# A selective-scan kernel: softplus of one batch in the prologue, of the next behind the first batch's scan

### What is the reference?

```python
x = silu(conv(hidden @ in_proj.T) + conv_b)              # per batch: 256 channels x 256 steps
dt_low, Bm, Cm = split(x_proj @ x, [8, 24])
dt = softplus(dt_proj @ dt_low + dt_proj_b)
A = -exp(A_log)                                          # 256 channels x 16 states
def step(state, inp):
    d, b, c, u = inp
    state = state * exp(d[..., None] * A) + (d * u)[..., None] * b[:, None, :]
    return state, einsum('bdn,bn->bd', state, c)
_, ys = scan(step, 0, (dt, B, C, u))
y = (ys + D * x) * silu(z)
```

### What was edited?

Before, the prologue's Exp, Ln, Relu and DVE's series cover batches 0 and 1 in one tile of 128x1024. Now they cover batch 0 alone (128x512). For batch 1 ScalarE still does Exp, Ln and Relu in the prologue, into the buffers that the convolution's taps have left. The rest, the series, the choice between series and logarithm, dt and w, DVE does in a new function between the eight units of batch 0 and the take of its y. ScalarE waits for that dt ahead of the decay of the ninth unit, GpSimd for that w ahead of the ninth unit's product with B.

```diff
+        e1, s1, f1 = taps[0], taps[1], taps[2].bitcast(I32)
 # ScalarE, prologue
-            act.activation(e0, s0, ACT.Exp, scale=-1.0).then_inc(S("exp_ready"), 1)
+            act.activation(e0[:, 0, :], s0[:, 0, :], ACT.Exp, scale=-1.0).then_inc(S("exp_ready"), 1)
+            act.wait_ge(S("conv_added"), 1)
+            act.activation(e1, s0[:, 1, :], ACT.Exp, scale=-1.0).then_inc(S("exp1_ready"), 1)
             act.wait_ge(S("exp_ready"), 1)
-            act.activation(wh[0], e0, ACT.Ln, bias=consts[:, 1:2])
+            act.activation(wh[0][:, 0, :], e0[:, 0, :], ACT.Ln, bias=consts[:, 1:2])
             act.wait_ge(S("vaug_ones"), 1)
-            act.activation(f0.bitcast(F32), e0, ACT.Relu, scale=-1.0, bias=small_c[:, :]).then_inc(S("ln_ready"), 1)
+            act.activation(f0[:, 0, :].bitcast(F32), e0[:, 0, :], ACT.Relu, scale=-1.0, bias=small_c[:, :])\
+               .then_inc(S("ln_ready"), 1)
+            act.wait_ge(S("exp1_ready"), 1)
+            act.activation(wh[0][:, 1, :], e1, ACT.Ln, bias=consts[:, 1:2])
+            act.activation(f1.bitcast(F32), e1, ACT.Relu, scale=-1.0, bias=small_c[:, :]).then_inc(S("ln1_ready"), 1)
 # ScalarE, decay(i)
+                if i == PAIRS:
+                    act.wait_ge(S("dt1_ready"), 1)
 # GpSimd, feed(i)
+                if i == PAIRS:
+                    pool.wait_ge(S("w1_ready"), 1)
 # DVE, prologue
-            e, s = e0, s0
+            e, s, dt0 = e0[:, 0, :], s0[:, 0, :], dth[0][:, 0, :]
...
-            link(v.copy_predicated(wh[0], f0, s))
-            link(v.tensor_tensor(dth[0], dth[0], wh[0], ALU.add))
-            v.tensor_tensor(wh[0], dth[0], uh[0], ALU.mult).then_inc(S("w_ready"), 1)
+            link(v.copy_predicated(wh[0][:, 0, :], f0[:, 0, :], s))
+            link(v.tensor_tensor(dt0, dt0, wh[0][:, 0, :], ALU.add))
+            v.tensor_tensor(wh[0][:, 0, :], dt0, uh[0][:, 0, :], ALU.mult).then_inc(S("w_ready"), 1)
+            v.wait_ge(S("exp1_ready"), 1)
 # DVE, new
+            def second_softplus():
+                dt1, w1 = dth[0][:, 1, :], wh[0][:, 1, :]
+                v.wait_ge(S("exp1_ready"), 1)
+                link(v.tensor_scalar(s1, e1, 0.2, None, ALU.mult))
+                link(v.scalar_tensor_tensor(s1, s1, -0.25, e1, ALU.add, ALU.mult))
+                link(v.scalar_tensor_tensor(s1, s1, 1.0 / 3.0, e1, ALU.add, ALU.mult))
+                link(v.scalar_tensor_tensor(s1, s1, -0.5, e1, ALU.add, ALU.mult))
+                link(v.scalar_tensor_tensor(s1, s1, 1.0, e1, ALU.add, ALU.mult))
+                v.wait_ge(S("ln1_ready"), 1)
+                link(v.copy_predicated(w1, f1, s1))
+                v.tensor_tensor(dt1, dt1, w1, ALU.add).then_inc(S("dt1_ready"), 1)
+                v.wait_ge(S("dt1_ready"), 1)
+                v.tensor_tensor(w1, dt1, uh[0][:, 1, :], ALU.mult).then_inc(S("w1_ready"), 1)
             for i in range(PAIRS):
                 unit(i)
+            second_softplus()
             take_y(0)
             first_norm(0)
             unit(PAIRS)
```

### What does the profiler show before the change?

One profiled execution on the slowest core, in us unless ns is written; L12 is line 12 of the kernel. 1 busy time (PEld: TensorE's weight loads), 2 busy tenths in 40 slices (PEclk: granted clock), 3 DMA queues, 4 the chain that ended last, 5 costly groups with the idle time before them and its releaser, 6 DMA issues. The chain is left out here.

```text
span 511.7 us, 7897 instructions
## 1 busy us (share of the span) xinstructions
PE 456.3 (89%) x2808; PEld 288.2 (56%) x2808; DVE 367.1 (72%) x664; ACT 271.0 (53%) x520; POOL 202.7 (40%) x234
## 2 busy tenths in 40 slices
PE   4749999899999999999959999999999879988895
PEld 1313356468666776778646455556664446454553
DVE  4799888996999899467755687777647674566522
ACT  3998975465556654331105567767564414333363
POOL 3436955999669745605631280111120011201010
PEclk9879979999999999999996999999999999999999
DMA  8737632554263327856766145450008600290011
GB/s 254 200 115 239 181 106 69 145 167 135 69 187 104 104 72 219 276 143 116 183 122 80 46 111 96 95 95 3 3 24 143 83 3 4 69 168 13 3 44 41
DMA packets 64610, 55.36 MB, mean 108 GB/s; under 512 B 5952, under 2 KB 53296, under 8 KB 64560
## 3 DMA queue, kind: packets, MB, share of 16 engines
q1 hardware_dynamic: 63708, 54.84, 44.3%
q10 hardware_dynamic: 864, 0.03, 0.1%
HBM read 45.48 MB, written 9.08 MB: 107 GB/s over the span
## 5 line engine op out<-in xcount | busy, mean ns | idle before, releaser
L1709 DVE TENSOR_REDUCE mx<-psum 128x2 f32<-128x512 f32 (+1 forms) x192 | 116.7, 642 | 48.8 <-PE psum L702 29.4
L1372 ACT ACTIVATE area<-psum 128x1024 f32<-128x1024 f32 x96 | 90.7, 952 | 73.4 <-PE psum L953 38.8
L1439 POOL TENSOR_TENSOR area<-area 128x1024 f32<-128x1024 f32 x31 | 74.0, 2390 | 41.6 <-DVE psum L1624 26.6
L660 PE MATMUL psum<-xnT,area 128*128 128x256 f32 x352 | 83.3, 385 | 1.1 <-DVE area L1758 1.1
L660 PEld LDWEIGHTS psum<-xnT,area 128*128 128x128 f32 x352 | 66.6, 193 | 17.5 <-issue 7.7
L1624 DVE TENSOR_TENSOR_SCAN psum<-psum,area 128x1024 f32<-128x1024 f32 x32 | 73.3, 2289 | 2.0 <-ACT psum L1142 1.5
L572 PE MATMUL psum<-heads_w,ident 128*128 128x512 f32 x128 | 62.5, 611 | 5.0 <-DVE heads_w L1629 5.0
L1507 POOL TENSOR_SCALAR mr<-mx 128x32 f32<-128x32 f32 x12 | 2.9, 243 | 155.6 <-issue 96.0
L702 PE MATMUL psum<-area 72*128 72x256 bf16 x256 | 48.5, 281 | 8.1 <-DMA area<-qd 5.5
L1142 ACT ACTIVATE psum<-area,negA 128x255 f32<-128x255 f32 x128 | 52.9, 461 | 0.0
L680 PE MATMUL psum<-area 128*128 128x256 f32 x176 | 43.0, 381 | 0.5 <-DVE area L1760 0.5
(11 more groups left out here) (235 smaller groups left out, 702.9 us busy)
## 6 DMA issues: line engine op xcount, KB each, us to landing
area<-bcd SPq DMA_DIRECT2D x64, 256.0 KB, 3.6
kd<-parts SPq DMA_DIRECT2D x18, 256.0 KB, 3.9
area<-kd SPq DMA_DIRECT2D x8, 576.0 KB
area<-qd SPq DMA_DIRECT2D x24, 192.0 KB
area<-q2d SPq DMA_DIRECT2D x8, 384.0 KB
area<-twd SPq DMA_DIRECT2D x14, 128.0 KB, 3.4
qd<-parts SPq DMA_DIRECT2D x12, 128.0 KB, 3.7
q2d<-parts SPq DMA_DIRECT2D x12, 128.0 KB
```

Of the source, the lines that this page charges most:

```text
L660: m = pe.matmul(psum[:, 6 + g % 2, L * n:L * n + L], gate_up_w[:, 4 * f + 2 * n + k, :], xnT[:, k, L * q:L * q + L], start=(k == 0), stop= ...
L1372: act.activation(Pb[2 * (g % 2) + kt][:, 0:2 * wide].rearrange("p (a b) -> p a b", a=2), psum[:, 2 + 2 * kt:4 + 2 * kt, 0:wide], ACT.Exp, ...
L1439: pool.tensor_tensor(dBu[i % 2], w[i // PAIRS].unsqueeze(1).to_broadcast([P, 2, 2, L]), Bs[i % BCR].unsqueeze(2).to_broadcast([P, 2, 2, L] ...
L1709: v.tensor_reduce(mx[:, u % 2, qt, h:h + 2], psum[:, jj, 0:2 * w].rearrange("p (j k) -> p j k", j=2), AX.X, ALU.max).then_inc(S("max"), 1)
```

### What were the times without the change?

| | us |
|---|---|
| time, median of 3 (lowest to highest) | 515.03 (510.39 to 515.81) |
| the profiled execution's own time | 513.64 |
| its span in the profile | 511.7 |
| TensorE busy, share of the span | 456.3, 89% |
| DVE busy | 367.1, 72% |
| ScalarE busy | 271.0, 53% |
| GpSimd busy | 202.7, 40% |

### Did it help?

The kernel now needs 1.9% more time.

The kernel takes 523.58 us after the change (median of four runs, 521.66 to 525.11) against 515.42 us before in the same rounds (510.39 to 518.71): a ratio of 1.019, 95% interval 1.010 to 1.028. The profiled execution took 522.25 us, its span is 520.3 us against 511.7.

The account below looks back on a forecast made before the run. The prediction took ScalarE's decay to set the prologue's pace and DVE's new chain, through the waits behind it, the batch boundary's. Its sum was 515.0 + 0 + 5.8 - 0.3 = 520.5 us, 8 times in 10 between 516.5 and 523.5.

Parts of the forecast that it names:

- the shorter prologue would gain nothing: Prologue: DVE's product is ready some 2.5 us earlier, but the first scan waits for ScalarE's decay; gain about zero.
- Three more of ScalarE's activations: Prologue: three added ScalarE activations ahead of the first decay, estimated at 0.3 us together.
- DVE's chain would last 4.7 us to the new dt: Batch boundary: DVE's added operations for the second batch take 4.7 us to the new dt, then 0.7 for w.
- the chain of waits up to the first cosine product: Batch boundary: decay waits for dt until about 66.2 us, csT's copy comes at 68.0 instead of 61.4, cosine product waits.
- The step that failed: Behind the batch boundary: turning of y, norm, router and gate-up products all start some 5.8 us later.
- The term for what is won back: After the delay: TensorE and DVE are busy, with little room to catch up; 0.3 us taken back.
- The way to the other side: Experts' products: TensorE's idle 2.73 us close up, shorter prologue gives 0.3; 517.8 us, within 1% (that band: chance 0.41).

### Why was the prediction wrong: the path was right, the price of a slower TensorE was left out?

The prediction was 520.5 us (516.5 to 523.5), slower by about 1%; measured were 523.58 us, a ratio of 1.019 (1.010 to 1.028). The direction was right, the size too small. Two of its terms were off by more than the total shows: the delay at the experts' products was 11.39 us where 5.8 stood in the sum, and 2.8 us of it were won back later where 0.3 stood there. In the profile 8.6 us were left instead of 5.5; that the forecast came as near as it did is in part luck.

The main cause of the loss: DVE's eight operations for the second batch's softplus, 5.5 us, now stand between the first batch's last unit and the take of its y, where all other engines wait for DVE (ScalarE 6.40 us, GpSimd 10.31, TensorE behind ScalarE 5.61), while in the prologue, where the second batch's share of this work had stood, it had cost nothing. With the prologue split as in the change and the eight operations left out, the kernel took 514.29 us, a ratio of 0.9995 (0.9956 to 1.0034) to the kernel before. While TensorE stood idle, its granted clock fell to half (0.50, which is 1.2 GHz), and the short products that lead to the experts took nearly twice as long (2.08 us for 1.13).

Point by point:

- That the shorter prologue would gain nothing was right. The first scan waited for ScalarE's decay before (0.63 us) and waits for it now (3.33 us); it starts at 32.82 instead of 32.63 us. Three more of ScalarE's activations ahead of that decay had been estimated at 0.3 us; the decay starts 0.20 us later, at 31.04 us.
- That DVE's chain would last 4.7 us to the new dt was right (4.81 us, from 61.62 to 66.43), and so was the chain of waits up to the first cosine product: the decay of the ninth unit (the second batch's first) waits for the new dt; ScalarE's copy of csT, a table of cosines and sines for a later attention, stands behind that decay; TensorE's cosine product waits for the copy, and the turning (transposition) of y stands behind it. The copy was put at 68.0 us and came at 68.17. With ScalarE copying csT ahead of that decay, the turning of y started at 68.10 instead of 71.33 us, and the kernel took 520.85 us.
- The step that failed is the next one: that the turning of y, the norm, the router and the experts' products would all be late by 5.8 us. It took TensorE's work behind the wait at the durations of before. The cosine product was 5.90 us late, but from there the clock was at half: the turning of y came 6.82 us late, the turning of the normalised x 10.97, the first scan among the experts' products, the eleventh unit's, 11.39. Of these 11.39 us, by the rows, 0.19 are the later first scan, 5.67 the wait with TensorE at full clock (from the first to the ninth unit's scan 39.99 us in a kernel where idle products, whose results nobody uses, filled TensorE's gap, 34.32 before), 1.41 the half clock up to the ninth unit (41.40 us without the idle products), and 4.12 come from there to the eleventh unit (18.50 us against 14.38).
- Where those last 4.12 us lie, TensorE's rows tell; its products stand there one behind the other. Behind the turning of y come two more products of the table, 3.78 us instead of 1.98: 1.80 us. From the start of the D product (the second batch's D * x) past the table's last product to the start of the turning of the normalised x it is 4.01 us instead of 2.11: 1.90 us. The other 0.42 come behind that, 0.30 of them in the experts' first products. A kernel in which the clock stays full through this stretch was not run, so that these 4.12 us are the clock's rests on the rows.
- They were hardly won back by keeping TensorE busy in the gap: with the idle products there the stretch still took 18.16 us, with the clock falling at 72.5 us, ahead of the D product. In the kernel before it falls too, at 69.4 us, but there the D product and the table's products were through, and the turning of the normalised x had begun (69.12 us). The change doesn't create the slow stretch; it pushes the path into it, and makes it longer (20.4 us instead of 6.8). How much of the path falls at half clock varies even without a delay: in the profile of the kernel with the split prologue and without the eight operations, the clock fell just behind the start of the D product (which took 1.76 us), and the stretch from the ninth to the eleventh unit's scan took 15.87 us, 1.5 more than before.
- The term for what is won back was too small as well: 0.3 us was put down, 2.8 were seen in the profile (11.39 late in the scans, 8.6 at the end). 1.8 of them are a shorter wait of TensorE for a load of q in the cross attention (5.06 us before, 3.25 after); the rest was not traced.
- The way to the other side that the prediction named, that TensorE's idle 2.73 us among the experts' products would close up, did not come about: the delay stayed between 11.3 and 11.4 us through that stage.

On the clock the Trainium skill, in "TensorE: Matmul & The Clock Gate", section "What's actually happening", says that "the default state is throttled, and activity releases the throttle", with 1.2 and 2.4 GHz as the two states. The trace agrees: the stretches show 0.50 or 1.00, mixed only where the clock changed, and the clock came back at 76.2 us before and at 88.0 us after, each time behind the start of the router's and the experts' unbroken products. In the kernel before, though, the clock fell at 69.4 us in a stretch in which TensorE is counted busy 2.00 of 2.00 us.

What stays open: how the loss divides between ScalarE's order and the clock in the measured times. The kernels with csT copied first, with idle products in TensorE's gap, and with both took 520.85, 520.76 and 521.38 us, ratios of 1.009 to 1.0125, and their intervals overlap. The division by rows is that of one execution of each kernel, and executions differ in their clock: of thirteen of the kernel before, the four that took 512.24 to 514.25 us had mean granted clocks of 0.967 and 0.968, the two that took 518.54 and 519.47 us had 0.955 and 0.956.

### What carries over to other kernels?

Work of an engine costs nothing in a prologue as long as another engine sets its end (here ScalarE's decay); the same work in a place where all engines wait for that engine's next result is paid in full, and before moving it one follows every semaphore that it will release, since a waiting instruction also holds what stands behind it in its engine's order (here a copy for another purpose, 6.7 us late). Where the new wait leaves TensorE idle ahead of a chain of short products, their durations are to be looked up in rows at half clock (here 2.07 us for 1.12), not in those of before. And the sum should look at where the clock falls in the kernel before: here the path was nearly through when it fell, at 69.4 us, so a delay of 5.9 us put it wholly into half clock, and it lost a second time.

### What did the runs show of the hardware?

- With 12.47 us of idle products put ahead of the cosine product, the clock fell at 84.5 us, after TensorE had gone over to the chain's short products without a gap; it is counted busy 4.00 of 4.00 us from 80 to 84 us (clock 1.00) and again from 84 to 88 us (0.55). In the kernel before it fell at 69.4 us, in a stretch counted busy 2.00 of 2.00 us. In these rows work done just before did not carry the clock through the chain, and the busy share did not show that it would fall.
- With the eight operations put on scratch data, for whose results nobody waits, DVE's first two, of 128x512 on SBUF operands, took 1.15 us (tensor_scalar) and 2.72 us (scalar_tensor_tensor) while GpSimd's products of 128x1024 ran at 59.98 to 64.81 us, and 0.41 and 0.69 us in the changed kernel, where GpSimd stood waiting for w. Scans, which read one operand from PSUM, took 2.27 to 2.30 us with or without GpSimd beside them. The Trainium skill, in "SBUF — State Buffer", section "Who interferes with whom", says that a DVE instruction with two SBUF inputs contends with a GpSimd instruction that reads SBUF, and that the second one to issue is held until the first is through; the rows here agree: the second operation, with two SBUF inputs, was issued at 62.64 us behind GpSimd's product of 62.28, and ended at 65.36 us, 0.55 us after that product, which is most of its own 0.69. (The first operation, with one SBUF input, ended at 62.61 us, 0.28 us after GpSimd's earlier product.)
